# Fixed positions for the attention steps of a slot, an FFN lag of five, and other places for transposes

### Which function is being tuned?

```python
# x: (16, 2048, 1024) fp32; 16 query heads, 4 key/value heads of 64, window 512, FFN width 4096
def attn(x):
    q = heads(x @ Wq.T); k, v = split(heads(x @ Wkv.T))
    q = rope(q / (norm(q) + 1e-6)); k = rope(k / (norm(k) + 1e-6))
    mask = (cols <= rows) & (cols > rows - 512)
    a = softmax(where(mask, q @ k.T / 8, -inf))
    return (a @ v) @ Wproj.T
def ffn(x):
    return relu(x @ w1 + b1) @ w2 + b2
x = x + layernorm(attn(layernorm(x)))
x = x + layernorm(ffn(layernorm(x)))
```

### Which lines change?

Positions are fixed: the steps of a half stand at the first of five positions each (half 0 at positions 0 to 4, half 1 at 5 to 9), where before a tile's steps were spread over the ten. The value matmul of a step comes at the end of the next position, that of a half's first step at the end of the one after (so two at positions 2 and 7), and the buffers E become four. `t3_out` goes from position 6 to position 0, `proj` from 6 and 7 to 5 and 6, `t2` from 8 and 9 to 7 and 9. The statistics, rstd and output of the third layer norm, which were done a slot after the projection, are done in the same slot (positions 8 and 9). FFN groups stand at 1, 2, 3, 4, 5, 6, 8, 9 instead of 0, 1, 2, 4, 5, 7, 8, 9, and lag five slots instead of six.

```diff
-F_POS = (0, 1, 2, 4, 5, 7, 8, 9)
-F_LAG = 6
+F_POS = (1, 2, 3, 4, 5, 6, 8, 9)
+F_LAG = 5
-def positions_at(i, s):
-    n = steps_of(i)
-    return [p for p in range(POSITIONS) if p * n // POSITIONS == s]
+def step_at(i, p):
+    n = len(chunks_of(i)) if i < NTILES else 0
+    return p // 5 * n + p % 5 if p % 5 < n else None
+VALUES_AT = [POSITIONS * i + p + (2 if p % 5 == 0 else 1)
+             for i in range(NTILES) for p in range(POSITIONS) if step_at(i, p) is not None]
+ENDED_AT = {VALUES_AT[half_end(k) - 1] + 1: k for k in range(2 * NTILES)}
...
-        E = [sb(f"E{p}", [128, 1024], BF16, first) for p in range(3)]
+        E = [sb(f"E{p}", [128, 1024], BF16, first) for p in range(4)]
... GpSimd
-            for i in range(NTILES + 2):
-                if 2 <= i <= NTILES + 1:
-                    ln3_out(i - 2)
+            for i in range(NTILES + 1):
...
                     x1_add(i - 1)
+                    ln3_out(i - 1)
... TensorE, piece(i, p)
-                if p in (6, 7) and 1 <= i <= NTILES:
-                    proj(i - 1, p - 6)
-                if p == 6 and 2 <= i <= NTILES + 1:
-                    t3_out(i - 2, max(8 * (i - F_LAG) + 5, 0))
-                if p in (8, 9) and j < NTILES:
-                    t2(j, p - 8)
+                if p == 0 and 2 <= i <= NTILES + 1:
+                    t3_out(i - 2, max(8 * (i - F_LAG), 0))
+                if p in (5, 6) and 1 <= i <= NTILES:
+                    proj(i - 1, p - 5)
+                if p in (7, 9) and j < NTILES:
+                    t2(j, (p - 7) // 2)
...
-                    ffn1(f, min(max(i - 2 + int(p > 6), 0), NTILES))
+                    ffn1(f, min(i - 1, NTILES))
... TensorE, the loop
+            n = 0
+            for i in range(NTILES + F_LAG):
                 for p in range(POSITIONS):
+                    s = step_at(i, p)
+                    if s is not None:
+                        scores(i, s)
                     piece(i, p)
+                    while n < len(VALUES_AT) and VALUES_AT[n] == POSITIONS * i + p:
+                        attend(n)
+                        n += 1
... ScalarE, piece(i, p)
-                if p == 1 and 2 <= i <= NTILES + 1:
-                    rstd_of(3, i - 2)
-                if p == 8 and 1 <= i <= NTILES:
+                if p == 7 and 1 <= i <= NTILES:
                     rstd_of(2, i - 1)
                 f = f_of(i, p)
                 if f is not None:
                     relu(f)
+                if p == 9 and 1 <= i <= NTILES:
+                    rstd_of(3, i - 1)
... ScalarE, the loop
+                    if s is not None:
+                        exps(i, s)
+                    if POSITIONS * i + p in ENDED_AT:
+                        recips(ENDED_AT[POSITIONS * i + p])
                     piece(i, p)
... VectorE, piece(i, p)
                 if p == 0 and 2 <= i <= NTILES + 1:
-                    ln3_stats(i - 2)
+                    t3_out(i - 2)
...
-                if p in (6, 7) and 1 <= i <= NTILES:
-                    pj_stats(i - 1, p - 6)
-                if p == 6 and 2 <= i <= NTILES + 1:
-                    t3_out(i - 2)
+                if p in (5, 6) and 1 <= i <= NTILES:
+                    pj_stats(i - 1, p - 5)
+                if p in (7, 9) and j < NTILES:
+                    t2_out(j, (p - 7) // 2)
+                if p == 7 and 1 <= i <= NTILES:
+                    pj_out(i - 1)
                 if p == 8 and 1 <= i <= NTILES:
-                    pj_out(i - 1)
-                if p in (8, 9) and j < NTILES:
-                    t2_out(j, p - 8)
+                    ln3_stats(i - 1)
... VectorE, the loop
+                    masked = s is not None and is_masked(i, s)
+                    if masked and p % 5 == 1:
                         mask(i, s)
                     piece(i, p)
+                    if masked and p % 5 == 0:
+                        mask(i, s)
+                    if POSITIONS * i + p in ENDED_AT:
+                        y_out(ENDED_AT[POSITIONS * i + p])
```

More of the change, by code:

```diff
@@ L73, in half_end @@
     return STEP0[i] + (steps_of(i) // 2) * (k % 2 + 1)
+TILE_OF = [i for i in range(NTILES) for _ in range(steps_of(i))]
+FIRST = [s % len(chunks_of(i)) == 0 for i in range(NTILES) for s in range(steps_of(i))]
+VALUES_AT = [POSITIONS * i + p + (2 if p % 5 == 0 else 1)
+             for i in range(NTILES) for p in range(POSITIONS) if step_at(i, p) is not None]
+ENDED_AT = {VALUES_AT[half_end(k) - 1] + 1: k for k in range(2 * NTILES)}
 MASKS = [0]
@@ L387, in scores, with attend @@
                 ins.then_inc(S["p_s"], 1)
-            def attend(i, s):
+            def attend(n):
+                i = TILE_OF[n]
+                s = n - STEP0[i]
                 ch = chunks_of(i)
@@ L392, in attend @@
                 j = ch[c]
-                n = STEP0[i] + s
                 if is_masked(i, s):
@@ L400, in attend @@
                 for h in range(2):
[L401 to L404, removed]
+                    o = (j % 6) * 256 + (2 * half + h) * 64
+                    e.matmul(YS[h * 64:(h + 1) * 64, 0:512], VR[:, o:o + 64],
+                             E[n % 4][:, h * 512:(h + 1) * 512],
                              start=(c == 0), stop=(c == len(ch) - 1), tile_position=(0, h * 64))
@@ L407, in attend @@
                     ins = e.matmul(YS[h * 64:(h + 1) * 64, 512:1024], ones[:, :],
-                                   E[n % 3][:, h * 512:(h + 1) * 512],
+                                   E[n % 4][:, h * 512:(h + 1) * 512],
                                    start=(c == 0), stop=(c == len(ch) - 1), tile_position=(0, h * 64))
@@ L536, in exps @@
                 e.wait_ge(S["p_s"], n + 1)
-                if n >= 3:
-                    e.wait_ge(S["p_av"], n - 2)
-                e.activation(E[n % 3][:, :], SS[:, :], AF.Exp, scale=0.125).then_inc(S["a_exp"], 1)
+                if n >= 4:
+                    e.wait_ge(S["p_av"], n - 3)
+                e.activation(E[n % 4][:, :], SS[:, :], AF.Exp, scale=0.125).then_inc(S["a_exp"], 1)
             def recips(k):
@@ L581, in act_program @@
             e.wait_ge(S["d_c"], 48)
[L582 to L593, removed]
-                for p in range(POSITIONS):
+            for i in range(NTILES + F_LAG):
+                for p in range(POSITIONS):
+                    s = step_at(i, p)
+                    if s is not None:
+                        exps(i, s)
+                    if POSITIONS * i + p in ENDED_AT:
+                        recips(ENDED_AT[POSITIONS * i + p])
                     piece(i, p)
@@ L677, in mask @@
                 e.wait_ge(S["a_exp"], n + 1)
-                e.tensor_tensor(heads(E[n % 3][:], 8), heads(E[n % 3][:], 8),
+                e.tensor_tensor(heads(E[n % 4][:], 8), heads(E[n % 4][:], 8),
                                 masks[:, which * 128:(which + 1) * 128].unsqueeze(1).broadcast_to((128, 8, 128)),
@@ L756, in dve_program @@
             t2_out(0, 1)
[L757 to L760, removed]
-                        mask(i, s)
[L762 to L770, removed]
+            for i in range(NTILES + 2):
+                for p in range(POSITIONS):
+                    s = step_at(i, p)
+                    masked = s is not None and is_masked(i, s)
+                    if masked and p % 5 == 1:
+                        mask(i, s)
                     piece(i, p)
+                    if masked and p % 5 == 0:
+                        mask(i, s)
+                    if POSITIONS * i + p in ENDED_AT:
+                        y_out(ENDED_AT[POSITIONS * i + p])
             e.wait_ge(S["d_b2"], 16)
```

### What did one profiled run look like?

One profiled execution on the slowest core, in us unless ns is written; L12 is line 12 of the kernel. 1 busy time (PEld: TensorE's weight loads), 2 busy tenths in 40 slices (PEclk: granted clock), 3 DMA queues, 4 the chain that ended last, 5 costly groups with the idle time before them and its releaser, 6 DMA issues.

```text
span 1665.6 us, 24001 instructions; the slowest of 8 cores (1662.0 to 1665.6 us)
## 1 busy us (share of the span) xinstructions
PE 1519.2 (91%) x7888; PEld 628.9 (38%) x7888; DVE 756.5 (45%) x1426; ACT 641.5 (39%) x1081; POOL 129.3 (8%) x132
## 2 busy tenths in 40 slices
PE   2567789999999989999999999997999999999998
PEld 0222233333333333333333333333444444444443
DVE  2566655556555465555555555421023333333333
ACT  1235455555555545556555565552410000000000
POOL 2011110110011111110010110010000000000000
PEclk8688999999999999999999999998999999999999
DMA  9952112214434353212122221157265345534521
GB/s 186 166 109 72 38 52 92 87 64 102 115 103 126 89 113 103 89 65 77 64 77 92 73 75 66 51 177 240 102 202 177 109 151 179 178 103 154 176 78 50
DMA packets 36791, 184.12 MB, mean 111 GB/s; under 512 B 4112, under 2 KB 4128, under 8 KB 33216
## 3 DMA queue, kind: packets, MB, share of 16 engines
q1 hardware_dynamic: 32400, 117.98, 20.6%
q0 software_dynamic: 4272, 64.60, 16.9%
HBM read 138.00 MB, written 75.50 MB: 128 GB/s over the span
## 4 chain that ended last, share of the span: by engine, by line
PE 71%; DVE 11%; issue 5%; ACTq 4%; ACT 3%; DMA 3%; DVEq 2%; POOL 0%; SPq 0%; POOLq 0%
PE FB L444 17%; PE YS L504 13%; PE SS L504 13%; PE DQ L360 7%; PE YS L402 4%; PE SS L383 3%; PE DK L350 3%; PE DQ L421 3%; ACTq L514 3%; PE YS L407 2%; PE DQ L444 2%; DVE sb_qn L648 2%; DMA sb_wq<-wq 2%; DVE sb_xr L710 2%; ACT sb_E L539 2%
## 5 line engine op out<-in xcount | busy, mean ns | idle before, releaser
L444 PE MATMUL FB<-sb_ln3T,sb_w 128*128 128x512 bf16 x1856 | 440.0, 380 | 4.5 <-ACT sb_hst L555 1.6
L539 ACT ACTIVATE sb_E<-SS 128x1024 bf16<-128x1024 f32 x280 | 285.6, 1020 | 119.8 <-PE SS L383 119.5
L555 ACT ACTIVATE sb_hst<-FB,sb_b1f 128x512 bf16<-128x512 f32 x232 | 159.4, 687 | 286.4 <-PE FB L444 275.6
L444 PEld LDWEIGHTS FB<-sb_ln3T,sb_w 128*128 128x128 bf16 x1856 | 173.6, 98 | 210.2 <-issue 22.8
L513 ACT ACTIVATE sb_st<-sb_st,sb_epsc 128x1 f32<-128x1 f32 x128 | 36.9, 288 | 446.9 <-DVE sb_st L786 425.7
L360 PE MATMUL DQ<-sb_wq,sb_lnT 128*128 128x512 bf16 x512 | 123.6, 386 | 9.1 <-DMA sb_wq<-wq 9.1
L402 PE MATMUL YS<-sb_E,sb_VR 128*64 128x512 bf16 x560 | 115.4, 407 | 16.0 <-DVE sb_yT L688 16.0
L678 DVE TENSOR_TENSOR sb_E<-sb_E,sb_masks 128x1024 bf16<-128x1024 bf16 x112 | 77.1, 689 | 106.1 <-ACT sb_E L539 104.8
L638 DVE TENSOR_REDUCE sb_st<-sb_sq 128x8 f32<-128x512 bf16 (+1 forms) x96 | 57.0, 594 | 148.1 <-ACT sb_sq L526 148.1
L383 PE MATMUL SS<-sb_qT,sb_KT 64*128 64x512 bf16 x560 | 110.9, 392 | 11.1 <-ACT sb_E L539 11.1
L781 DVE TENSOR_TENSOR sb_w<-SS,sb_w 128x512 f32<-128x512 f32 x32 | 22.1, 691 | 197.7 <-PE SS L504 113.7
(11 more groups left out here) (78 smaller groups left out, 1531.5 us busy)
## 6 DMA issues: line engine op xcount, KB each, us to landing
hs<-sb_hst SPq DMA_DIRECT2D x64, 512.0 KB, 3.7
sb_xa<-x SPq DMA_DIRECT2D x32, 512.0 KB, 6.2
sb_xr<-x SPq DMA_DIRECT2D x32, 512.0 KB, 7.0
x1s<-sb_xr SPq DMA_DIRECT2D x32, 512.0 KB, 2.7
sb_hb<-hs POOLq DMA_DIRECT2D x4, 4096.0 KB, 17.6
sb_w<-hs POOLq DMA_DIRECT2D x4, 4096.0 KB, 17.5
sb_w<-x1s SPq DMA_DIRECT2D x32, 512.0 KB, 4.6
y<-sb_w SPq DMA_DIRECT2D x32, 512.0 KB, 3.0
```

The costliest lines, as they stand in the source:

```text
L444: ins = e.matmul(f_bank(f)[:, :], w1[:, off:off + 128], ln3T[sup % 2][:, c * 512:(c + 1) * 512], start=(c == 0), stop=(c == 7))
L539: e.activation(E[n % 3][:, :], SS[:, :], AF.Exp, scale=0.125).then_inc(S["a_exp"], 1)
L555: e.activation(hst[b % 2][:, (f % 4) * 512:(f % 4) * 512 + 512], f_bank(f)[:, :], AF.Relu, bias=b1f[:, m:m + 1]).then_inc(S["a_f"], 1)
```

### How fast was the old version?

| | before |
|---|---|
| time, median of 3 runs | 1667.34 us (1667.15 to 1669.84) |
| profiled execution: its time, span of the slowest core | 1667.18 us, 1665.6 us |
| spans of the 8 cores | 1662.0 to 1665.6 us |
| TensorE busy | 1519.2 us (91%) |
| VectorE, ScalarE, GpSimd busy | 756.5, 641.5, 129.3 us |

### Faster or slower?

Change in run time: +0.81%.

| | after |
|---|---|
| time, median | 1683.42 us |
| ratio to before | 1.0081, 95% interval 1.0059 to 1.0103 (slower by 10 to 17 us) |
| profiled execution: its time, span of the slowest core | 1683.58 us, 1682.0 us |
| spans of the 8 cores | 1670.3 to 1682.0 us (mean 1676.7; before 1664.2) |

The account below looks back on a forecast made before the run. The prediction took TensorE to bound the kernel from 250 us on. Full slots +13 us, slots one to four about +1, and about 6 us of idle time filled in slot five sum to +8: 1675 us, range 1651 to 1692.

Parts of the forecast that it names:

- The old waits go: TensorE, 250 to 1060 us: waits of 21.3 us for copied queries and 7.4 us for the previous half's result nearly vanish.
- The chain takes 11.4 us: Second projection's end to ln3's transposes: 11.4 us with ScalarE's queueing, against 9.8 us of TensorE work; 1.6 us waited per slot.
- Full slots cost 13 us more: 250 to 1060 us: 26 slots with 2.0 us of waits each, 52 us instead of 35 to 39, so +13.
- the price of a slot: TensorE's waits in each full slot: 1.6 us for the chain and perhaps 0.4 us for other things, 2.0 us.
- The strongest way to the other side: ScalarE without queueing: 8.7 us chain under 9.8 us of TensorE work, about 1640 us; 0.31 for faster by over 0.2%.
- The lag of five fills 6 us of idle time: Slot five gets eight FFN groups, TensorE busy there 43 of 50 us; fills about 6 us of idle time.
- Slots one to four lose about 1 us: Slots without FFN work: the old small waits go but the same chain is exposed, about +1 us.
- the first two terms: About +1 us for slots one to four and +13 us for the full slots.

### Why the forecast of a small loss was right, and where it was wrong

The forecast was 1675 us, 8 us slower than before; the kernel took 1683.42 us, and the ratio means 10 to 17 us slower. The main cause is the one it named: ln3's transposes stand at the start of a slot, right behind the chain that feeds them (projection, its statistics, residual, x1, ln3's statistics, ln3), and TensorE waits there 47.7 us in the span. This is shown from two sides. With ScalarE and VectorE taking up that chain earlier, and nothing else moved, the wait from 250 to 1060 us fell from 32.6 to 2.0 us and the span of an undisturbed core from 1679.9 to 1623.7 us. With the lag of six in both, moving the transposes alone to the middle of the slot took a core's span from 1681.3 to 1647.2 us. The rest of the change was a gain that this hides: with the transposes in mid-slot and a lag of six the kernel was faster than before, at a ratio of 0.989 (0.9845 to 0.9935).

Step by step:

- *The old waits go* (28.7 us for copied queries and for the previous half's result): right. The first fell to 3.3 us, at another place (the first layer norm's transposes), the second to nothing, over the same stretch.
- *The chain takes 11.4 us with ScalarE's queueing against 9.8 us of TensorE's work, so 1.6 us are waited in each slot*: right. From the statistics to the transposes it was 11.6 us at one boundary, the wait there was 1.58 us (so TensorE had 10.0 us of work), and the mean 1.42 us (32.7 us in 23 waits). The queueing was as foreseen, 2.2 us at one rstd and 0.65 us at the other. The Trainium skill, "TensorE: Matmul & The Clock Gate", section "Architectural detail: the array is 16× 32×32, not 1× 128×128", calls the queues of ScalarE and VectorE strictly first in, first out; the trace agrees, with an rstd ready at 849.85 us that started at 850.50 us, behind the relu issued ahead of it.
- *Full slots cost 13 us more* (26 slots with 2.0 us of waits each, 52 us, against 35 to 39): the price of a slot was right, the number of slots wrong. From 250 to 1060 us there are 23 full slots, not 26. Waits rose from 35.3 to 47 us (the rows of at least 0.2 us added up), which is 2.0 us a slot, and slots 7 to 29 took 7.6 us more as mean of the cores. With 23 slots the forecast's own price would have given 9 (46 us against 37).
- *The strongest way to the other side, about 1640 us if the chain met no queue on ScalarE*: the mechanism was right, though the queue is not all gone. With ScalarE and VectorE taking the chain up earlier it took 9.9 us, 1.1 of them still behind an exponential, and the kernel 1628.56 us with all cores near 0.97.
- *The lag of five fills 6 us of idle time*: about right, and not settled. Against the lag of six, as mean of the eight cores, the stretch to slot 7 grew by 8.7 us for 13.8 us of FFN work put in, and the tail shrank by 13.6 us, 5.6 us in all; one core alone shows 1.4 us.
- *Slots one to four lose about 1 us*: not seen. They took 114.9 us before and 114.7 us after as mean of the cores, which lie up to 2.6 us apart, and 112.7 us with the lag of six.
- *The step that failed is a term left out: the tail.* The forecast priced the exposed chain for full slots and the first ones alone. With the lag of six the tail took 13.8 us longer than before as mean of the cores (178.6 against 164.8 us), with 10.9 us of waits for ln3 on one core, and on one core each moving ln3's transposes gave 10.2 us of it back. There the steps and FFN groups that cover the chain run out, so the wait grows to 5.0 us and the work behind it starts at a lower clock (granted 0.50 for 3.4 us).

The terms as measured, as means of the eight cores, are -3.9 us up to slot 7, +8.3 for slots 7 to 29 and +13.8 for the tail, all with the lag of six against before, and -5.6 for the lag; they add up to the 12.5 us between the mean spans (1664.2 to 1676.7) within 0.1 us. The forecast had +1, +13, nothing and -6. That it came within 9 us of the time is in part luck: the tail that it left out was partly offset by the 4.9 and 4.7 us that it had too much in the first two terms.

### What carries over to other kernels?

When a consumer is moved up to its producer, add up the whole chain between them with the queue of each engine that it passes, and compare it with the work that the waiting engine has in between; here 11.6 us against 10.0. If it is exposed, first move the chain's few small instructions ahead of long ones in those queues: two rstd pairs and one residual step, moved together, turned a loss of 0.8% into a gain (ratio to before 0.9857). Then look at the queue again: an instruction that gets ahead of one long neighbour can come to stand behind another, as the third layer norm's rstd did (1.1 us instead of 0.65). Price the same chain also at the ends of the program, where the work that covers it runs out, and count the slots from the trace before multiplying.

### What did the runs show of the hardware?

The same short wait cost more in some slots, and on some cores, than on others. In most slots of the slowest core of the changed kernel TensorE's clock stayed granted in full (1.00 in every 50 us window from 650 to 950 us), with waits such as the 1.58 us above. In one slot a wait of 1.78 us was followed by work at the lower level; TensorE's timeline there:

```profile
959.57 0.61 PE L440 MATMUL FB<-sb_ident,sb_ln 128*128 128x128 bf16 x8 [1.78 <-POOL sb_ln L295]
960.11 0.64 PE L413 MATMUL YS<-sb_E,sb_VR 128*64 128x512 bf16 x2
...
961.65 2.77 PE L360 MATMUL DK<-sb_wkv,sb_lnT 128*128 128x512 bf16 x8
964.26 1.89 PE L454 MATMUL FB<-sb_ln3T,sb_w 128*128 128x512 bf16 x7
```

The key projection's eight matmuls took 2.77 us, where a group at full clock takes 1.89. The granted clock was 0.51 from 960 to 962 us, the lower of its two levels (1.2 and 2.4 GHz), and 0.64, a mean of both, from 962 to 964 us; that slot took 37.43 us, where full slots take 35.49. The length of the wait alone does not decide: in this slot all eight cores waited 1.78 to 1.79 us, and it took 37.4 us on cores 0, 4 and 6, but 35.9 us on the five others. Cores 1 and 5 kept a granted clock of 1.00 from 550 to 650 us too, where the six others had 0.98; their slots 7 to 29 took 804.5 and 804.6 us, those of the six others 806.2 to 807.9 us.

In the kernel with the chain taken up earlier, cores 2 and 3 lost their time outside the full slots (slots 7 to 29 took 767.9 to 768.0 us on both, as on core 4): core 3 had a granted clock of 0.77 from 1110 to 1180 us and 0.81 from 1180 to 1250 us, the latter with TensorE busy throughout, with matmuls of up to 438 ns beside the usual 379, and ended 24.7 us behind core 4. What sets this off was not tried.
